# Order of TensorE's small groups between the projection groups: x turned right behind the scores, two block states in one place

## Chip, cores and metric

The kernel runs on one core of a Trainium2 chip. The metric is the device time of one execution in microseconds (us); three runs of the kernel before are shown, and one execution of it was profiled.

## What is computed

The reference normalises x (32 sequences of 512 tokens, 256 channels) and adds to it a selective state-space layer and a mixture of experts with one expert per token:

```
xn = _layernorm(x)
x_in, z = split(xn @ W_in.T)                  # 512 channels each
xc = silu(causal_conv(x_in, 4 taps) + conv_b)
B, C, dt = xc @ W_x.T  (64, 64, 1);  dt = softplus(dt);  A = -exp(A_log)
h = exp(A*dt) * h + x_t (B_t*dt);  y_t = h C_t          # scan over 512 tokens, 64 states
out_ssm = ((y + xc*D) * silu(z)) @ W_out.T
sel = argmax(softmax(xn @ gate_w + gate_b))             # 8 experts
out = x + out_ssm + (xn @ expert_w[sel] + expert_b[sel])
```

## The kernel before

The 32 sequences are worked on as 16 pairs; the two sequences of a pair are called ab = 0 and 1 in the code. The scan is done in four blocks of 128 tokens (KB = 4). Within a block, seven levels of scores (function `scores`, 64 by 64 products of decayed keys and queries, tile `cb` into PSUM tile `level`) are masked by VectorE into the matrix `gm`; between blocks a state `hst` is carried. Then y is a product of `gm` with the turned x (`xct`), plus a product of `cb` with the carried state.

Each engine runs a list of steps written out by hand. `step(n, do_ab, do_cd)` does the first half of the work (turning and projecting x, convolution, B, C, dt, router) for pair m = n + 1 and the second half (scores, states, y, output product) for pair n. There are 17 steps: n = -1 does the first half alone, n = 0 to 14 do both, n = 15 the second half alone. Steps 1 to 12 are six rounds of a loop of two steps. Afterwards a tail gathers tokens by expert, multiplies them by the expert's matrix and scatters the result to the output.

TensorE's order in a step that does both halves: `scores` of level 0; four times x of pair m turned (`turn_x`, L394) around four groups `turn_xc` of the first sequence of pair n (L465); then 16 projection groups `project(m, u)` for u = 0 to 15 (L414, six matmuls of 512 columns each, in the type fp32r, into four PSUM banks `yout0`, `yout1`, `proj0`, `proj1` in turn), and between them, by tables of u, the small groups of pair n. These are: `scores` of level 1 to 6 at u = 0, 2, 4, 6, 8, 10 (`SCORES_AT`; 8 matmuls, each two passes of fp32, that use 64 rows of the array, L476); `turn_xc` of the second sequence (four transposes of 128 by 128 of xc into a stage bank, L465) at the u's of `TURN_AT`; `turn_keys` at u = 12 (three transposes, L484); and `block_state` 0, 1, 2 (two matmuls of 512 columns in two passes of fp32, one on either half of the array's columns, L493). Behind u = 15 stands `products_y` (L510 with `gm`, L517 with `hst`), then the router's logits (L437), the second half of `products_y`, B, C and dt (L428), transposes (L444, L451) and the output product `product_out` (L537).

ScalarE copies every stage bank out: `xct_copy` for a turned block, `state_copy` for a block state, both through `staged` (L633), in an order of its own that uses the same tables of u. Beside these it copies each projection group: for even u a scaled copy into `xc` (L651), for odd u `gz` (L648), and silu in place (L658). There are two stage banks, used in turn, so a group waits until the group two before it in that list has been copied out. VectorE masks the levels (L835), decays keys (L958), does the three further taps of each convolution (L814) and carries the states (`carry_states`, L966), which needs `state_copy` 1 and 2; `products_y` needs the carried states for its last part, and for its banks 2 and 3 the convolution of u = 14 and the ScalarE copy of u = 15.

Of the kernel before, what the change touches and what calls it, by code (L numbers as in the profile page):

```python
# [38 lines left out]
LEV = LEVELS  # L39
KQ = LEVELS + 1  # L40
SCORES_AT = {2 * (l - 1): l for l in range(1, LEVELS)}
TURN_AT = {1: 0, 3: 1, 5: 2, 7: 3}
STATES = KB - 1
STATE_AT = 12
TOT_AT = [2 * L - (2 * L >> l) for l in range(LEVELS + 1)]
YOUT = 2 * CD + 4
SOFTPLUS = 14
# [52 lines left out]
def after(eng, sem, value):  # L100

    if not isinstance(value, int) or value > 0:
        eng.wait_ge(sem, value)
# [21 lines left out]
def mamba_moe(nc, x, w_in, w_x, w_out, conv, a_row, gate_w, gate_b, ew, eb, mask, ident_d, upper_d,  # L125
# [13 lines left out]
    with ExitStack() as ctx:  # L139
# [223 lines left out]
        def _(pe):  # L363
# [18 lines left out]
            def turn_x(m, ab, k):  # L382

                u = ab * KD + k
                if u == 0:
                    after(pe, xn_ready, m.count(1, 1))
                if u < 2:
                    unit_done(m.plus(-1), 4 * CD - 2 + u)
                    after(pe, yout_done, m.plus(-2).count(YOUT, 2 * CD))
                else:  # L390
                    after(pe, proj_done, m.count(DONE, u - 1))
                ps = proj_bank[u % 2]
                for j in range(KB):
                    ins = pe.transpose(ps[:, j * P:(j + 1) * P], xn[m.par][:, ab * KB + j, k * P:(k + 1) * P], ident[:, :])  # L394
                ins.then_inc(proj_full, 1)
# [72 lines left out]
            def scores(n, l):  # L468

                after(pe, kq_ready, n.count(KQ, l + 1))  # L470
                after(pe, level_done, n.count(LEV, l))
                for j in range(KB):
                    for ab in range(2):
                        left, q = (cb[ab * DS:(ab + 1) * DS, t, j * P:(j + 1) * P] for t in (1, 0))
                        right = q.rearrange("p (g t h) -> p g t h", t=2, h=1 << l)[:, :, 1, :]
                        ins = pe.matmul(level_bank[ab][:, j * P:j * P + P // 2], left, right, start=True, stop=True)  # L476
                ins.then_inc(level_full, 1)
# [9 lines left out]
            def block_state(n, j):  # L487

                if j == 0:
                    after(pe, stage_copied, n.count(STAGE, C_BK + 1))  # L490
                ps = stage.begin(n, STAGE, C_ST + j)
                for ab in range(2):
                    ins = pe.matmul(ps[ab * DS:(ab + 1) * DS, :], bkt[:, j * P + ab * DS:j * P + (ab + 1) * DS],  # L493
                                    xct[:, ab, j, :], start=True, stop=True)
                ins.then_inc(stage_full, 1)
# [46 lines left out]
            def step(n, do_ab, do_cd):  # L542
                m = n.plus(1)
                if do_cd:
                    scores(n, 0)
                if do_ab:
                    turn_x(m, 0, 0), turn_x(m, 0, 1)
                if do_cd:
                    for j in range(KB):
                        turn_xc(n, 0, j)  # L550
                if do_ab:
                    turn_x(m, 1, 0), turn_x(m, 1, 1)
                for u in range(16):
                    if do_ab:
                        project(m, u)
                    if do_cd and u in SCORES_AT:
                        scores(n, SCORES_AT[u])
                    if do_cd and u in TURN_AT:
                        turn_xc(n, 1, TURN_AT[u])
                    if do_cd and u == STATE_AT:  # L560
                        turn_keys(n)
                    if do_cd and u > STATE_AT:
                        block_state(n, u - STATE_AT - 1)
                if do_cd:
                    products_y(n, 0, do_ab)
                if do_ab:
                    logits(m, 0), logits(m, 1)
                if do_cd:
                    products_y(n, 1, do_ab)
                if do_ab:  # L570
                    for g in range(3):
                        token_products(m, g)
                if do_ab:
                    after(pe, stage_copied, m.count(STAGE, B_BC + 3))
                    turn_states(m, B_CT, bc[:, 1, :, :])
                    turn_logits(m)
                if do_cd:
                    product_out(n, 0)
                if do_ab:
                    after(pe, bdt_ready, m.count(1, 1))  # L580
                    turn_states(m, B_BT, bdt)
                    after(pe, dta_ready, m.count(1, 1))
                    turn_states(m, B_DT, dta)
                if do_cd:
                    product_out(n, 1), product_out(n, 2)
                if do_ab:
                    rank(m)
                if do_cd:
                    product_out(n, 3)
# [40 lines left out]
        def _(act):  # L630
# [4 lines left out]
            def bank(pair, k):  # L635
                return stage_bank[(pair.off * STAGE + k) % 2]
# [41 lines left out]
            def state_copy(n, j):  # L678
                staged(n, C_ST + j, hst[:, j, :], bank(n, C_ST + j)[:, :])
# [17 lines left out]
            def step(n, do_ab, do_cd):  # L697
                m = n.plus(1)
                if do_ab:
                    high_part(m, 0), high_part(m, 1)  # L700
                if do_cd:
                    for j in range(KB):
                        xct_copy(n, 0, j)
                if do_ab:
                    high_part(m, 2), high_part(m, 3)
                for u in range(16):
                    if do_ab:
                        units(m, [u])
                    if do_cd and u in TURN_AT:
                        xct_copy(n, 1, TURN_AT[u])  # L710
                    if do_cd and u == STATE_AT:
                        staged(n, C_BK, bkt[:, :], bank(n, C_BK)[:, 0:STATES * P])
                    if do_cd and u > STATE_AT:
                        state_copy(n, u - STATE_AT - 1)
                if do_ab:
                    for v in range(2 * CD):
                        if X_UNIT[v] > 15 - LAG:
                            silu_x(m, v)
                    switch_table(ACT.Exp)
                w = 2 * DS + 1  # L720
                if do_ab:

                    after(act, bdtc_ready, m.plus(-1).count(1, 1))
                    for ab in range(2):
                        staged(m, B_LOGIT + ab, lgt[:, ab, :], bank(m, B_LOGIT + ab)[0:LOW + E, :], ACT.Identity, bias=gb[:, :])
                if do_cd:
                    for v in range(4):
                        gated_high(n, v)
                for g in range(3):
                    if do_ab:  # L730
                        nq = min(3, QB - 3 * g)
                        after(act, stage_full, m.count(STAGE, B_BC + g + 1))
                        ps = bank(m, B_BC + g)[:, 0:nq * w].rearrange("p (q n) -> p q n", n=w)
                        for t in range(2):
                            act.activation(bc[:, t, 3 * g:3 * g + nq, :], ps[:, :, t * DS:(t + 1) * DS], ACT.Copy)
                        act.activation(raw_dt[:, 3 * g:3 * g + nq], ps[:, :, 2 * DS], ACT.Copy).then_inc(stage_copied, 1)
                    if do_cd:
                        gated_high(n, 4 + g)
                if do_cd:
                    gated_high(n, 7)  # L740
                if do_ab:
                    after(act, softplus_step, m.count(SOFTPLUS, 1))
                    act.activation(sp[1][:, :], sp[0][:, :], ACT.Exp).then_inc(exp_ready, 1)
                if do_ab:

                    after(act, yout_full, m.plus(-1).count(YOUT, 2 * CD))
                    staged(m, B_CT, cb[:, 0, :], bank(m, B_CT)[:, :])
                    staged(m, B_LGT, lg[:, :, :], bank(m, B_LGT)[:, 0:QB * E].rearrange("p (q e) -> p q e", e=E))
                    staged(m, B_BT, cb[:, 1, :], bank(m, B_BT)[:, :])
                    staged(m, B_DT, tots[:, 0:L], bank(m, B_DT)[:, :], ACT.Exp)  # L750
                if do_ab:
                    switch_table(ACT.Silu)
                    staged(m, B_RANK, rk[:, :], bank(m, B_RANK)[:, 0:2 * E])
                    clear_gm(m)
# [486 lines left out]
```

## Time and profile before

| | |
|---|---|
| runs shown | 1566.64, 1568.05, 1572.24 us; median 1568.05 |
| the profiled execution | 1569.2 us |
| its span, first to last instruction | 1567.4 us |
| mean granted TensorE clock | 0.946 of full speed |
| TensorE matmul busy | 1429.4 us (91% of the span), 10112 instructions |
| TensorE weight load busy | 1200.2 us (77%) |
| VectorE busy | 1154.0 us (74%) |
| ScalarE busy | 675.0 us (43%) |
| GpSimd busy | 530.0 us (34%) |
| the chain that ended last | TensorE 79%, issue 9%, VectorE 5%, ScalarE 3% |

The span is the time from the first to the last instruction on the core; the execution's own time lies 1.8 us above it. The page of the profile gives busy time for each engine; the timeline gives an instruction's start and duration, with the idle time of the engine before it and what ended that idle time in brackets. Matmuls overlap one another, so what a group costs is read from starts: from the start of one group to the start of the next.

### The profile page before, as it was taken

What the parts mean: (1) busy time and instruction counts of PE and PEld (TensorE: products, weight loads), DVE (VectorE), ACT (ScalarE), POOL (GpSimd) and SP (SyncE); (2) the same over time, 40 slices, a digit from 0 to 9 for tenths busy, and PEclk for the clock granted to TensorE, in tenths of its full rate; (3) what the DMA queues carried; (4) which work ended last, traced back from release to release, by engine and by line L of the source; (5) the groups of instructions that cost most, each with busy time, mean ns of one, the idle gap of its engine ahead of it and who ended that gap; (6) DMA issues with size and microseconds to landing.
All of it is one profiled execution on the core that took longest, in us unless ns stands there. A gap on an engine that the chain in (4) does not pass through costs nothing.

```text
span 1567.4 us, 31909 instructions
## 1 busy us (share of the span) xinstructions
PE 1429.4 (91%) x10112; PEld 1200.2 (77%) x10113; DVE 1154.0 (74%) x2497; ACT 675.0 (43%) x1372; POOL 530.0 (34%) x595
## 2 busy tenths in 40 slices
PE   5699999999999999999999999999999967777876
PEld 4679797879797979797879797979797846566664
DVE  6678787878787878787878787878787745555543
ACT  4454545454535453545454535454545411122221
POOL 0303232322322232223232323232323271665555
PEclk9799999999999999999999999999999959888888
DMA  4010202020302030203030302030302062777775
GB/s 142 17 38 15 95 15 95 19 91 8 102 12 98 8 102 13 98 4 106 9 102 8 102 11 100 5 105 7 102 8 75 12 211 68 233 225 226 226 223 168
DMA packets 97421, 129.49 MB, mean 83 GB/s; under 512 B 12864, under 2 KB 84035, under 8 KB 97156
## 3 DMA queue, kind: packets, MB, share of 16 engines
q1 hardware_dynamic: 77604, 74.85, 15.7%
q0 software_dynamic: 19680, 52.79, 9.3%
q8 instruction: 89, 1.46, 0.4%
q14 instruction: 48, 0.39, 0.1%
HBM read 74.83 MB, written 53.81 MB: 82 GB/s over the span
## 4 chain that ended last, share of the span: by engine, by line
PE 79%; issue 9%; DVE 5%; ACT 3%; POOL 2%; DMA 1%; SPq 1%; DVEq 0%; POOLq 0%; ACTq 0%
PE proj L414 12%; PE yout L537 11%; PE yout L414 11%; PE level L476 8%; PE stage L428 6%; PE yout L624 5%; PE stage L493 3%; PE stage L465 3%; PE yout L510 3%; PE level L624 3%; PE proj L510 3%; PE proj L394 2%; PE stage L437 2%; PE yout L517 1%; PE stage L444 1%
## 5 line engine op out<-in xcount | busy, mean ns | idle before, releaser
L814 DVE SCALAR_TENSOR_TENSOR xc<-proj,convs,xc 128x511 f32<-128x511 f32 (+2 forms) x192 | 143.3, 746 | 39.0 <-ACT xc L651 34.4
L1194 POOL DMA_INDIRECT out_x<-xc,pos x136 | 135.2, 994 | 100.6 <-DVE pos L1099 61.0
L1138 POOL DMA_INDIRECT xs_dram<-xn,pos x128 | 130.6, 1020 | 109.1 <-DVE pos L943 75.0
L537 PE MATMUL yout<-wout_hi,gy_hi 128*128 128x256 f32 x512 | 155.1, 303 | 8.1 <-DVE gy_lo L861 8.1
L476 PEld LDWEIGHTS level<-cb 64*128 64x128 f32 x1792 | 115.3, 197 | 60.0 <-issue 53.6
L476 PE MATMUL level<-cb 64*128 64x64 f32 x1792 | 130.9, 288 | 23.4 <-DVE gm L835 15.0
L814 DVE SCALAR_TENSOR_TENSOR xc<-yout,convs,xc 128x511 f32<-128x511 f32 (+2 forms) x192 | 143.1, 745 | 10.6 <-ACT xc L651 6.1
L537 PE MATMUL yout<-wout_hi,gy_lo 128*128 128x256 f32 x512 | 150.8, 295 | 0.0
L537 PE MATMUL yout<-wout_lo,gy_hi 128*128 128x256 f32 x512 | 150.6, 294 | 0.0
L958 DVE TENSOR_TENSOR cb<-cb,tots 128x512 f32<-128x512 f32 x112 | 77.8, 694 | 98.8 <-PE level L476 98.8
L1138 POOL DMA_INDIRECT rs_dram<-res,pos x128 | 125.1, 977 | 66.2 <-issue 37.8
L1113 POOL TENSOR_SCALAR var_eps<-mv 128x8 f32<-128x8 f32 x16 | 3.9, 241 | 423.3 <-DVE mv L788 423.3
L775 ACT ACTIVATE xc<-proj 128x256 f32<-128x256 f32 x136 | 50.6, 383 | 196.7 <-PE proj L608 195.6
L1120 POOL TENSOR_TENSOR bdt<-bc,sp 128x512 f32<-128x512 f32 x16 | 24.8, 1548 | 302.7 <-DVE sp L898 302.7
L428 PE MATMUL stage<-wx,xc 128*128 128x129 f32 x1024 | 120.2, 278 | 2.8 <-ACT lgt L633 2.8
L428 PEld LDWEIGHTS stage<-wx,xc 128*128 128x128 f32 x1024 | 117.2, 193 | 5.0 <-issue 3.2
L861 DVE TENSOR_TENSOR gy_lo<-gz,gy_hi 128x512 fp32r<-128x512 f32 x128 | 97.9, 786 | 26.9 <-ACT gy_hi L672 26.8
L414 PE MATMUL proj<-xt_hi,win_hi 128*128 128x512 f32 x256 | 111.3, 435 | 0.0
L414 PE MATMUL yout<-xt_hi,win_hi 128*128 128x512 f32 x256 | 111.3, 435 | 0.0
L537 PEld LDWEIGHTS yout<-wout_hi,gy_hi 128*128 128x128 f32 x512 | 103.6, 202 | 8.5 <-issue 8.2
L537 PEld LDWEIGHTS yout<-wout_hi,gy_lo 128*128 128x128 f32 x512 | 103.8, 203 | 0.0
L537 PEld LDWEIGHTS yout<-wout_lo,gy_hi 128*128 128x128 f32 x512 | 103.8, 203 | 0.0
(167 smaller groups left out, 3483.5 us busy)
## 6 DMA issues: line engine op xcount, KB each, us to landing
xn<-xs_dram SPq DMA_DIRECT2D x136, 128.5 KB, 3.0
xc<-rs_dram SPq DMA_DIRECT2D x136, 128.0 KB, 3.1
xn<-in_x SPq DMA_DIRECT2D x16, 1024.0 KB, 8.1
res<-in_x SPq DMA_DIRECT2D x16, 1024.0 KB, 5.8
out_x<-xc,pos POOLq DMA_INDIRECT x136, 3.4
xs_dram<-xn,pos POOLq DMA_INDIRECT x128
rs_dram<-res,pos POOLq DMA_INDIRECT x128, 2.4
xc<-in_ew SPq DMA_DIRECT2D x1, 2048.0 KB, 18.4
```

The costliest lines, as they stand in the source:

```text
L414: ins = pe.matmul(ps[:, :], wi[:, k, w], xi[:, k, ab, :], start=(n == 0), stop=(n == 3 * KD - 1))
L428: ins = pe.matmul(ps[:, s * w:(s + 1) * w], blk(xc[m.par], ab, j)[:, c, :], wx[:, c, :], start=(c == 0), stop=(c == CD - 1))
L476: ins = pe.matmul(level_bank[ab][:, j * P:j * P + P // 2], left, right, start=True, stop=True)
L510: pe.matmul(unit_bank[v][:, j * P:(j + 1) * P], xct[:, ab, j, c * P:(c + 1) * P], gm[:, ab, j * P:(j + 1) * P], start=(j == 0), stop=False ...
L537: ins = pe.matmul(ps[:, s * DM:(s + 1) * DM], g[:, c, :], w[:, c, :], start=(k == 0), stop=(k == 3 * CD - 1))
L624: ins = pe.matmul(py[:, 0:DM], xt_t[r % 2][:, k * P:(k + 1) * P], ew_sb[:, bass.ds(col[r] + k * DM, DM)], start=(k == 0), stop=(k == KD - 1))
L775: act.activation(xt_t[r % 2], proj_bank[r % 2][:, 0:DM], ACT.Copy).then_inc(t_copied, 1)
L814: ins = dve.scalar_tensor_tensor(out_c[:, s:L], unit_bank[u % 4][:, 0:L - s], convs[:, c, DC - 1 - s:DC - s], out_c[:, s:L], ALU.mult, ALU ...
L861: dve.tensor_tensor(gy_lo[n.par][:, c, ab, :], g, gy_hi[n.par][:, c, ab, :].bitcast(F32), ALU.subtract).then_inc(gated, 1)
L958: dve.tensor_tensor(grown, grown, other, ALU.mult).then_inc(kq_ready, 1)
L1138: pool.indirect_dma_start(dst, bass.IndirectOffsetOnAxis(ap=pos[pair.par][:, q:q + 1], axis=0), rows_sb[:, q, :], None).then_inc(sent, 16)
L1194: pool.indirect_dma_start(out[:, :], bass.IndirectOffsetOnAxis(ap=tok_i[r], axis=0), rs_t[r], None, bounds_check=T - 1, oob_is_err=False). ...
```

## The change

Three tables change, and with them the lists of TensorE and ScalarE alike. The second sequence's x is turned one projection group earlier, directly behind the scores of a level, where before a projection group stood between them. The third block state (number 2) moves ahead of projection group 15, directly behind the second (number 1). What each group computes is the same, and so is the number of instructions.

```
-TURN_AT = {1: 0, 3: 1, 5: 2, 7: 3}
+TURN_AT = {0: 0, 2: 1, 4: 2, 6: 3}
 STATES = KB - 1
-STATE_AT = 12
+KEYS_AT = 12
+STATES_AT = {13: (0,), 14: (1, 2)}
...
                     if do_cd and u in TURN_AT:
                         turn_xc(n, 1, TURN_AT[u])
-                    if do_cd and u == STATE_AT:
+                    if do_cd and u == KEYS_AT:
                         turn_keys(n)
-                    if do_cd and u > STATE_AT:
-                        block_state(n, u - STATE_AT - 1)
+                    if do_cd and u in STATES_AT:
+                        for j in STATES_AT[u]:
+                            block_state(n, j)
...
                     if do_cd and u in TURN_AT:
                         xct_copy(n, 1, TURN_AT[u])
-                    if do_cd and u == STATE_AT:
+                    if do_cd and u == KEYS_AT:
                         staged(n, C_BK, bkt[:, :], bank(n, C_BK)[:, 0:STATES * P])
-                    if do_cd and u > STATE_AT:
-                        state_copy(n, u - STATE_AT - 1)
+                    if do_cd and u in STATES_AT:
+                        for j in STATES_AT[u]:
+                            state_copy(n, j)
```

TensorE's list in a step of the loop, from the end of projection group 0, before the change (L414 is a projection matmul, L476 the scores, L465 the turned x; L103 are register instructions that work out what a wait waits for):

```order
L414 MATMUL yout0<-xt_hi,win_lo 128x512
L103 REGISTER_ALU x2
L476 MATMUL level<-cb 128x64 x8
L103 REGISTER_ALU
L414 MATMUL yout1<-xt_hi,win_hi 128x512
L414 MATMUL yout1<-xt_lo,win_hi 128x512
L414 MATMUL yout1<-xt_hi,win_lo 128x512
L414 MATMUL yout1<-xt_hi,win_hi 128x512
L414 MATMUL yout1<-xt_lo,win_hi 128x512
L414 MATMUL yout1<-xt_hi,win_lo 128x512
L103 REGISTER_ALU
L465 MATMUL stage0<-ident,xc1 128x128 x4
```

The same place on TensorE after the change, where all line numbers are one higher:

```order
L415 MATMUL yout0<-xt_hi,win_lo 128x512
L104 REGISTER_ALU x2
L477 MATMUL level<-cb 128x64 x8
L104 REGISTER_ALU
L466 MATMUL stage0<-ident,xc1 128x128 x4
L104 REGISTER_ALU
L415 MATMUL yout1<-xt_hi,win_hi 128x512
L415 MATMUL yout1<-xt_lo,win_hi 128x512
```

The four transposes moved ahead of the six matmuls of the next projection group; this comes four times in a step.

TensorE's list from the end of projection group 14 (bank `proj0`) to the first product of y, before the change (L493 is a block state, L510 a product of y):

```order
L414 MATMUL proj0<-xt_hi,win_lo 128x512
L493 MATMUL stage0<-xct,bkt 64x512 x2
L103 REGISTER_ALU
L414 MATMUL proj1<-xt_hi,win_hi 128x512
L414 MATMUL proj1<-xt_lo,win_hi 128x512
L414 MATMUL proj1<-xt_hi,win_lo 128x512
L414 MATMUL proj1<-xt_hi,win_hi 128x512
L414 MATMUL proj1<-xt_lo,win_hi 128x512
L414 MATMUL proj1<-xt_hi,win_lo 128x512
L103 REGISTER_ALU
L493 MATMUL stage1<-xct,bkt 64x512 x2
L103 REGISTER_ALU x2
```

And after the change:

```order
L415 MATMUL proj0<-xt_hi,win_lo 128x512
L494 MATMUL stage0<-xct,bkt 64x512 x2
L104 REGISTER_ALU
L494 MATMUL stage1<-xct,bkt 64x512 x2
L104 REGISTER_ALU
L415 MATMUL proj1<-xt_hi,win_hi 128x512
L415 MATMUL proj1<-xt_lo,win_hi 128x512
L415 MATMUL proj1<-xt_hi,win_lo 128x512
L415 MATMUL proj1<-xt_hi,win_hi 128x512
L415 MATMUL proj1<-xt_lo,win_hi 128x512
L415 MATMUL proj1<-xt_hi,win_lo 128x512
L104 REGISTER_ALU x2
```

The last block state moved ahead of projection group 15, so the first product of y now stands directly behind a projection group. ScalarE's list moves in the same way: the copy of a turned block stands ahead of the `gz` copy of the next group instead of behind it, and the copy of state 2 ahead of the `gz` copy of group 15. VectorE, GpSimd and SyncE have the lists that they had.

## Rows read from the trace of the kernel before

**Rows 1.** Busy time by stretch: three whole steps, and the stretch that holds rows 7.

```profile
core 0: us, PE busy (x) PEld busy (x) DVE busy (x) ACT busy (x) POOL busy (x), PEclk, DMA share, GB/s
781.38:858.44 77.06, 75.31 (x582) 63.56 (x582) 63.05 (x126) 38.56 (x77) 22.18 (x26) 1.00 0.17 56
1093.63:1171.27 77.64, 76.64 (x582) 65.08 (x581) 63.73 (x127) 38.45 (x77) 23.88 (x28) 0.98 0.16 55
466.55:544.70 78.15, 76.75 (x581) 64.92 (x581) 63.13 (x126) 38.88 (x77) 22.07 (x26) 0.98 0.16 55
...
1284.00:1291.00 7.00, 6.20 (x16) 1.77 (x16) 1.56 (x3) 1.68 (x3) 4.82 (x6) 0.52 1.01 354
```

**Rows 2.** What PE waited for: us in total, times, longest us.

```profile
PE stage L444 <- ACT raw_dt L736: 10.5, 16, 0.7
PE stage L444 <- POOL bdt L1120: 5.0, 7, 2.0
```

**Rows 3.** Timeline of PE: start us, us, instruction; projection groups 0 to 2.

```profile
631.68 0.40 PE L414 MATMUL yout<-xt_hi,win_lo 128*128 128x512 f32 x1
632.01 1.11 PE L476 MATMUL level<-cb 64*128 64x64 f32 x16
633.05 0.50 PE L414 MATMUL yout<-xt_hi,win_hi 128*128 128x512 f32 x1
633.39 0.40 PE L414 MATMUL yout<-xt_lo,win_hi 128*128 128x512 f32 x1
...
634.32 0.39 PE L414 MATMUL yout<-xt_hi,win_lo 128*128 128x512 f32 x1
634.55 0.60 PE L465 MATMUL stage<-ident,xc 128*128 128x128 f32 x4
634.90 0.48 PE L414 MATMUL proj<-xt_hi,win_hi 128*128 128x512 f32 x1
635.22 0.40 PE L414 MATMUL proj<-xt_lo,win_hi 128*128 128x512 f32 x1
```

**Rows 4.** Timeline of PE at a step's start: level-0 scores, then transposes directly behind.

```profile
703.09 1.11 PE L476 MATMUL level<-cb 64*128 64x64 f32 x16
704.13 1.09 PE L394 MATMUL proj<-ident,xn 128*128 128x128 f32 x8
705.06 1.04 PE L465 MATMUL stage<-ident,xc 128*128 128x128 f32 x8
```

**Rows 5.** Timeline of PE: states 1 and 2 around group 15, then y.

```profile
662.36 1.08 PE L493 MATMUL stage<-xct,bkt 128*64 128x512 f32 x4
663.37 0.50 PE L414 MATMUL proj<-xt_hi,win_hi 128*128 128x512 f32 x1
...
664.62 0.40 PE L414 MATMUL proj<-xt_hi,win_lo 128*128 128x512 f32 x1
664.95 1.08 PE L493 MATMUL stage<-xct,bkt 128*64 128x512 f32 x4
665.96 2.05 PE L510 MATMUL yout<-gm,xct 128*128 128x128 f32 x16
667.85 1.95 PE L510 MATMUL proj<-gm,xct 128*128 128x128 f32 x16
```

**Rows 6.** Timeline of PE: the second half's products of y, behind the logits.

```profile
673.24 1.95 PE L510 MATMUL yout<-gm,xct 128*128 128x128 f32 x16
```

**Rows 7.** Timeline of PE in step 15: three block states in one place.

```profile
1285.70 5.29 PE L493 MATMUL stage<-xct,bkt 128*64 128x512 f32 x12 [0.58 <-ACT bkt L633]
1290.92 2.05 PE L510 MATMUL yout<-gm,xct 128*128 128x128 f32 x16
```

**Rows 8.** Timeline of DVE and ACT beside rows 5, with idle time before.

```profile
663.27 2.32 DVE L814 SCALAR_TENSOR_TENSOR xc<-proj,convs,xc 128x511 f32<-128x511 f32 x3 [2.20 <-ACT xc L651]
666.79 0.75 DVE L966 SCALAR_TENSOR_TENSOR hst<-hst,tots 128x512 f32<-128x512 f32 x1 [0.54 <-ACT hst L633]
...
660.87 0.60 ACT L633 ACTIVATE hst<-stage 128x512 f32<-128x512 f32 x1 [0.60 <-PE stage L493]
665.06 0.60 ACT L648 ACTIVATE gz<-proj 128x512 f32<-128x512 f32 x1 [0.81 <-PE proj L414]
```

## Prediction

> **What bounds the kernel now.** I read the busy time by stretch first, one step at a time [rows 1]. A step that does both halves takes 77 to 80 us. In the shortest kind, 77.06 us long and at full granted clock throughout, TensorE has matmuls in flight for 75.31 us, VectorE is busy for 63.05 and ScalarE for 38.56. So TensorE sets the length of these steps, and only what shortens TensorE's own list, or makes it wait less, can shorten them. What TensorE waits for comes second [rows 2]: the two waits that return in every step or nearly so are the transpose of C behind ScalarE's copy of dt (10.5 us over 16 steps) and that of B times dt behind GpSimd (5.0 us, 7 times). Both stand behind the second half of the products of y, far from the places that change, and both start from TensorE's own earlier work, so they move with it. No wait in the projection stretch comes near them. What is left to gain lies between instructions: the starts in the timeline [rows 3 to 6], read as distances.
>
> Two of the step lengths in [rows 1] differ by the clock alone. In the 77.64 us step the granted clock (2.4 GHz else) falls to its lower level, 1.2 GHz, once, in the output products behind the 0.7 us wait for dt; in the 78.15 us step it falls behind the gap that ends a round of the loop. I price such falls by length: 0.6 us (77.64 less 77.06) and 1.1 us (78.15 less 77.06) each.
>
> **Part 1: x turned right behind the scores.** Undisturbed projection matmuls start 0.23 us apart (from 633.39 to 634.32 are four such distances [rows 3]). A group put between them costs more than its own work, since its neighbours start late. Scores: from the last matmul ahead of them (631.68) to the second behind them (633.39) is 1.71 us. Their parts are 0.33 to the first score, 1.04 to the next projection matmul, 0.34 to the one after. Less the two plain distances (0.46) they cost 1.25. The four transposes: from 634.32 to 635.22 is 0.90, in parts 0.23, 0.35, 0.32, so they cost 0.44, which is four transposes at 0.11 (eight in a row take 0.93 with 0.05 of entry [rows 4]) and almost nothing for entry and exit. Apart, the pair costs 1.69.
>
> Behind the change the order is projection, scores, transposes, projection. The transition from scores to transposes stands in the trace once a step, at level 0 [rows 4]: 1.04 from the scores' start to the first transpose, the same as to a projection matmul, and the first eight transposes are busy for 1.09 us where the next eight take 1.04, so the first one behind scores costs 0.05 more. Then the transposes' own 0.35 and the 0.32 behind them follow as before. The sum is 0.33 + 1.04 + 0.35 + 0.05 + 0.32, less 0.46, that is 1.63 to 1.64. The 0.11 by which the second projection matmul behind scores is late (0.34 against 0.23) is gone, and 0.05 of it comes back in the transposes. **Saving: 0.055 us** a pair, four pairs in each of the 15 steps that project: 60 x 0.055 = 3.3 us.
>
> Bounds: nothing at least, should the transposes behind levels 1 to 6 (whose moving columns are read in strides) start as late as projection matmuls do; at most the whole 0.11, so 6.6 us.
>
> **Part 2: block states 1 and 2 in one place.** Before the change [rows 5]: 0.33 to enter (as for scores), 1.01 from the state's start to projection 15, 0.34 for its second matmul; then again 0.33 and 1.01, now to the first product of y. That product's second matmul is late too: the sixteen behind the state are busy for 2.05 us, those behind other 512-column matmuls for 1.95 [rows 6], which is 0.10. Sum 3.12, beyond what projection 15 takes itself. After the change the parts are: 0.33 in, two states back to back, 0.34 for the second matmul of projection 15, 0.23 from its last matmul to y (as to a transpose [rows 3]), no 0.10.
>
> What two adjoining states take is shown only in step 15, where nothing is projected [rows 7]: from 1285.70 to 1290.92 three states take 5.22 us, and the granted clock there is 0.52, its lower level [rows 1]. A state is two passes over 512 columns. At the full clock one alone takes 1.01, so of 5.22 us six passes plus one entry and exit of 0.10 make 0.853 a pass, 0.427 at twice the clock, and 2 x 0.427 + 0.15 = 1.01 agrees. The added state then costs 0.854: the pair takes 1.86. Sum after: 0.33 + 1.86 + 0.34 + 0.23 = 2.76. **Saving: 0.35 us** a step (0.36 less the rounding of the rows), 15 x 0.35 = 5.3 us. Step 15 had its states together already and gains nothing.
>
> Bounds: at least 0.20 a step (the pair taking 2.02, as two apart, of which the removed entry stays gained) or 3.0 us; at most 0.41 (half of rows 7's 5.22 taken whole, 1.81 for the pair) or 6.2 us. I take 0.35, since it uses both the full-clock row and the slow one.
>
> **What moves besides, costed at nothing, and its cover.** ScalarE now copies the turned block ahead of `gz`. The transposes end about 0.5 us before the following projection group has its last matmul, and the copy takes 0.6, so `gz` starts when its group is done, as before. The stage bank that a turn needs was read out a turn earlier, over 3 us before. State 2 needs its bank free of state 0, whose copy ends at 661.5 [rows 8], where the new state 2 starts at about 663.2. ScalarE copies state 2 before the `gz` of group 15 (0.60 us, at 665.06 now [rows 8]), whose group ends some 0.9 us later than before; so that copy ends at about 666.5. Bank 3 of `products_y` waits for it and is filled from about 668.1; bank 2 needs the convolution that ends at 665.6 [rows 8] and is filled from 667.5 (667.85 now [rows 5]). Covered by 1.6 and 1.9 us. If the former cover went, TensorE would wait by as much as the copy is late.
>
> VectorE gains: it waits 0.54 us for state 2's copy [rows 8], which now comes more than 1 us earlier, so its carry and statistics end ahead of the first product of y instead of just behind it. Loads and scatters have no step moved across them; TensorE's register instructions stay as many.
>
> **The sum.** 3.3 + 5.3 = 8.6 us off. Against the profiled execution, 1569.2 (span 1567.4), this is 1560.6. That execution stands 1.15 above the median of the runs shown, 1568.05, and for the median I forecast **1559.5 us**, 0.55% less. A measurement of this kernel can tell about 0.5% (7.8 us) from no change, so the forecast lies just past that mark.
>
> Here a rule of the Trainium skill gives another sum. TensorEngine Tiling (Array Packing), Key Properties, says that changing the tiling mode drains the array. Scores use 64 rows, states 64 columns, transposes and projections the full array; by that rule alone the number of mode changes falls in part 2 only, and part 1 is worth nothing. The trace agrees that each way in and out has a price, but shows two that are unlike: 0.11 for a projection's second matmul behind scores, 0.05 for a transpose's.
>
> **Rivals.**
> 1. *Only the states gain.* The late start behind scores is the price of leaving them, whoever follows. Then 5.3 us: 1562.8. For it: the 1.04 from scores is the same for both followers. Against it: 0.05 in [rows 4] is half of 0.11. It is what the drain rule above would have.
> 2. *More than the sum.* The upper bounds, 6.6 + 6.2 = 12.8 us: 1555.3. VectorE's earlier carry may let it run ahead where it is close behind TensorE; the busy times in [rows 1] say that it has room already.
> 3. *Given back behind.* A later meeting of engines has its own pace, and the wait for GpSimd's product [rows 2] grows by what TensorE is early: about 1568. Against it: that product starts from copies of TensorE's own sums, and moves with them.
> 4. *Slower.* The changed places, scores and transposes together with no projection between them, are a stretch in which the clock falls to 1.2 GHz once in each step. The price by the step lengths in [rows 1] is 1.1 us, or up to 1.6 where no wait behind takes part of it (0.02 of a 78 us step at lower clock): 15 x 1.1 to 15 x 1.6 is 16 to 24 us, less 8.6, so 1576 to 1584, say 1580. It decides from some 8 such falls on, where the gain is used up. For it: falls stand at both places where TensorE has small work or a gap. Against it: step 781.38 holds level-0 scores with 32 transposes behind them and has the clock at 1.00 to the end.
>
> The Trainium skill bears on the fourth: TensorE: Matmul & The Clock Gate, Part 4 (PE-mode transpose), says that transposes do not engage the full clock. By it the pairs would lower the clock, to 1580 or above. The trace does not agree for runs this short: transposes at 0.11 us, and the step of 77.06 us at full clock.
>
> That the change does not do what it says is excluded by the two lists.
>
> **How the numbers follow.** Forecast 0.60; rival 1 0.17; rival 2 0.10; rival 3 0.08; rival 4 0.05. Inside the forecast the falls of the clock add a spread: shorter steps meet them elsewhere, and two or three more or fewer of them (0.6 to 1.1 us each) are 3 us either way. The forecast is only 0.8 us past the 7.8 us mark, so I give 0.36 of its 0.60 to faster and 0.24 to same. Rival 1 gives 0.03 to faster and 0.14 to same, rival 2 all to faster, rival 3 all to same, rival 4 all to slower: 0.49, 0.46, 0.05. The range runs from 1554.0 (12.8 off and a fall or two fewer) to 1568.0 (3.0 off, the lower bound, and 3 us of falls); it leaves out rival 4 and the tails.
>
> **What would show it.** In the profile after: scores start, 1.04 us on a transpose, 0.40 on the next projection matmul, 0.32 on its second; states 1 and 2 as one group with 1.86 us to projection 15; the products of y behind it busy for 1.95 instead of 2.05; steps at full clock of 76.5 us in place of 77.06; no VectorE wait before the second carry. Part 1 is wrong if the pair of scores and transposes still costs 1.69, part 2 if two states take 2.02. The whole is wrong if TensorE has a new wait behind ScalarE in the projection stretch, or if the number of falls of the clock changes by more than three.

## The result, and the profile after

| | before | changed |
|---|---|---|
| first set of runs (4 and 4) | 1569.98 us median, 1566.64 to 1572.24 | 1555.92 us median, 1553.49 to 1556.93 |
| ratio, 95% interval | | 0.991, 0.9885 to 0.9935 |
| all runs of this study (69 and 17) | 1568.05 us median, 1562.82 to 1572.24 | 1556.93 us median, 1552.68 to 1564.49 |
| profiled execution | 1569.2 us, span 1567.4 | 1553.49 us, span 1551.6 |

The time is 14.1 us lower by the medians of the first set and 11.1 us (0.71%) by those of all runs. The forecast was 1559.5, in a range of 1554.0 to 1568.0.

Busy time by stretch in the changed kernel, for whole steps as in [rows 1]: two without a fall of the clock and one with a fall in its output products.

```profile
150.17:226.64 76.47, 74.70 (x582) 63.71 (x582) 63.89 (x127) 39.06 (x77) 23.86 (x27) 1.00 0.17 56
1085.41:1161.52 76.11, 74.71 (x582) 63.70 (x581) 63.84 (x127) 38.97 (x77) 23.79 (x27) 1.00 0.17 56
...
851.77:930.64 78.87, 76.11 (x583) 65.23 (x582) 64.48 (x129) 38.98 (x77) 24.99 (x29) 0.98 0.17 56
```

The first is the one to hold beside the 77.06 us of [rows 1]: 0.59 us less, in the same code of the loop and at full clock. The second belongs to a step written out behind the loop. The third also contains the gap at the end of a round of the loop.

What TensorE waited for at the places of [rows 2]:

```profile
PE stage L445 <- ACT raw_dt L739: 10.5, 16, 0.7
PE stage L445 <- POOL bdt L1123: 5.7, 9, 2.0
```

The first is unchanged. The second grew by 0.7 us over the whole span in this profile. In the two later profiles of the changed kernel it is 5.4 and 4.5 us against the 5.0 before, so nothing was given back there that can be told from no change.

TensorE's timeline at the first changed place, which answers to [rows 3]:

```profile
702.68 0.40 PE L415 MATMUL yout<-xt_hi,win_lo 128*128 128x512 f32 x1
703.01 1.11 PE L477 MATMUL level<-cb 64*128 64x64 f32 x16
704.05 0.66 PE L466 MATMUL stage<-ident,xc 128*128 128x128 f32 x4
704.46 0.48 PE L415 MATMUL yout<-xt_hi,win_hi 128*128 128x512 f32 x1
704.78 0.40 PE L415 MATMUL yout<-xt_lo,win_hi 128*128 128x512 f32 x1
```

The distances are 0.33, 1.04, 0.41, 0.32: 2.10 us from the last projection matmul ahead to the second behind. Less two plain distances of 0.23 that is 1.64 for the pair, where apart they cost 1.69.

The second changed place, which answers to [rows 5]:

```profile
732.78 0.39 PE L415 MATMUL proj<-xt_hi,win_lo 128*128 128x512 f32 x1
733.10 1.94 PE L494 MATMUL stage<-xct,bkt 128*64 128x512 f32 x8
734.97 0.51 PE L415 MATMUL proj<-xt_hi,win_hi 128*128 128x512 f32 x1
735.31 0.40 PE L415 MATMUL proj<-xt_lo,win_hi 128*128 128x512 f32 x1
...
736.24 0.39 PE L415 MATMUL proj<-xt_hi,win_lo 128*128 128x512 f32 x1
736.47 1.95 PE L511 MATMUL yout<-gm,xct 128*128 128x128 f32 x16
```

Two states take 1.87 us to the next projection matmul, the first product of y starts 0.23 behind the last projection matmul, and its sixteen matmuls are busy for 1.95 instead of 2.05.

VectorE and ScalarE beside it, which answer to [rows 8]:

```profile
734.02 2.32 DVE L817 SCALAR_TENSOR_TENSOR xc<-proj,convs,xc 128x511 f32<-128x511 f32 x3 [2.19 <-ACT xc L653]
736.25 1.53 DVE L969 SCALAR_TENSOR_TENSOR hst<-hst,tots 128x512 f32<-128x512 f32 x2
...
736.67 0.60 ACT L650 ACTIVATE gz<-proj 128x512 f32<-128x512 f32 x1 [0.99 <-PE proj L415]
```

The two carries of the state follow each other without the 0.54 us of idle time between them. The `gz` copy of group 15 ends at 737.3; its bank is filled from about 739.

The place of one small gain is not in any list of waits. Ahead of the first block state the distance is larger than ahead of the others:

```profile
729.97 0.40 PE L415 MATMUL yout<-xt_hi,win_lo 128*128 128x512 f32 x1
730.50 1.08 PE L494 MATMUL stage<-xct,bkt 128*64 128x512 f32 x4
```

It is 0.53 here where an undisturbed entry takes 0.33; in the kernel before it is 0.51 on average over the 14 steps, so it was there already. The state waits for ScalarE's copy of the keys, which ends at 730.37, and since the projection matmul ahead of it is in flight for 0.40, only 0.13 of the distance lies outside a matmul, and the timeline marks no idle time.

### The profile page after: what moved, and what is told of

It is laid out like the page before. It is cut to its first block, busy times and chain, and to the rows that moved or that the text cites. A ratio compares the mean times of both kernels' runs of the same rounds, so it can differ in the third digit from the quotient of the medians.

```text
span 1551.6 us, 31909 instructions
## 1 busy us (share of the span) xinstructions
PE 1409.9 (91%) x10112; PEld 1194.2 (77%) x10113; DVE 1155.5 (74%) x2497; ACT 682.2 (44%) x1372; POOL 530.9 (34%) x595
## 4 chain that ended last, share of the span: by engine, by line
PE 75%; issue 10%; DVE 6%; ACT 3%; DMA 2%; POOL 2%; SPq 1%; DVEq 0%; POOLq 0%; ACTq 0%
PE proj L415 12%; PE yout L538 11%; PE yout L415 10%; PE level L477 8%; PE stage L429 6%; PE yout L626 4%; PE stage L466 4%; PE stage L494 3%; PE yout L511 3%; PE proj L511 3%; PE level L626 3%; PE proj L395 2%; PE stage L438 2%; PE yout L518 1%; PE stage L445 1%
## 5 line engine op out<-in xcount | busy, mean ns | idle before, releaser
L415 PE MATMUL yout<-xt_hi,win_hi 128*128 128x512 f32 x256 | 108.0, 422 | 0.0
L415 PE MATMUL proj<-xt_hi,win_hi 128*128 128x512 f32 x256 | 107.9, 421 | 0.0
```

What stands on the lines that cost most here:

```text
L415: ins = pe.matmul(ps[:, :], wi[:, k, w], xi[:, k, ab, :], start=(n == 0), stop=(n == 3 * KD - 1))
```

## The experiments

The texts put on record ahead of the runs name rival accounts with letters. Theory A is that the gain is work between groups alone, and that each part keeps its own; theory B, that the parts help one another; theory C, that what is left over comes from where the falls of the clock lie; theory D, that the new order itself makes falls rarer or waits shorter, beyond its work.

The main reading of each run is one sum: the time from the scores of level 1 to the transpose of C (the first transpose behind the B, C and dt products), added over the 14 steps 1 to 14 of a profile. Both ends are starts of groups in TensorE's timeline, and the granted clock is 1.00 from one to the other in all 14 steps of every profile, so the sum holds work and short waits alone. By 14 it gives a step, and times 15 the whole, since step 0 has the same order.

| kernel | sum over 14 steps | a step against before | times 15 | measured against before, same set |
|---|---|---|---|---|
| before | 762.98 | | | |
| changed (`after`, `after_again`, `after_third`) | 754.58, 754.45, 754.47 | -0.60 | -9.1 | -14.1, -11.3, -11.0 |
| turns_only | 759.25 | -0.27 | -4.0 | -3.6 |
| states_only | 758.13 | -0.35 | -5.2 | -4.9 |
| before_later | 762.93 | 0.00 | +1.6, once | +0.4 |
| after_later | 754.52 | -0.60 | -9.1 + 1.6 | -11.7 |
| before_longer | 764.91 | +0.14 | +2.1 | +2.8 |
| after_longer | 759.48 | -0.25 | -3.8 | -3.5 |
| three_states, three_again | 749.91, 749.92 | -0.93 | -14.0 | -10.5, -11.2 |
| three_early | 747.68 | -1.09 | -16.4 | -15.8 |
| late_pair | 751.49 | -0.82 | -12.3 | -11.1 |

The stretch in step 12 of four kernels, by the columns of [rows 1]; the second number is its length. Before:

```profile
1023.46:1077.99 54.53, 53.72 (x403) 43.43 (x402) 44.24 (x76) 27.22 (x52) 12.90 (x13) 1.00 0.20 68
```

Turns only:

```profile
1018.92:1073.17 54.25, 53.44 (x402) 43.43 (x402) 44.25 (x76) 27.69 (x52) 12.81 (x13) 1.00 0.21 69
```

States only:

```profile
1016.14:1070.31 54.17, 53.38 (x403) 43.58 (x402) 44.26 (x76) 27.25 (x52) 12.91 (x13) 1.00 0.21 69
```

The whole change:

```profile
1014.91:1068.84 53.93, 53.12 (x403) 43.59 (x402) 44.28 (x76) 27.71 (x52) 12.87 (x13) 1.00 0.21 69
```

All four at full clock: 0.28, 0.36 and 0.60 us less than before, and 0.28 + 0.36 is 0.64 against 0.60 for both, or 0.61 by the sums over 14 steps. The parts add.

**Each part alone**, `turns_only`:

```
-TURN_AT = {1: 0, 3: 1, 5: 2, 7: 3}
+TURN_AT = {0: 0, 2: 1, 4: 2, 6: 3}
```

> Only the turned x stands behind the scores; the block states stay where they were. Theory A (the savings are the transitions between groups, and each part keeps its own): the first scores of level 1 to the first of level 6 and on to the keys is 0.26 us shorter than in the kernel before, the products of y behind the states are as late as before, and the whole is 60 x 0.065 = 3.9 us shorter, plus or minus some 3 us for where the clock falls. Theory B (the parts help one another, since only both together shorten the waits behind): clearly less than 3.9 us, near nothing. Theory C (part of the 14 us measured for the whole change comes from where the falls of the clock lie, in the steps and in the tail over the tiles of the experts): the steps show 0.26 us each, and the rest of the difference is in whole falls of the clock.

Measured: 1563.97 against 1567.54 us, ratio 0.997 (0.9954 to 0.9985).

`states_only`:

```
-STATE_AT = 12
+KEYS_AT = 12
+STATES_AT = {13: (0,), 14: (1, 2)}
...
```

> Only block states 1 and 2 stand together. Theory A: from the first block state to the logits a step is 0.32 us shorter than before, nothing is gained ahead of it, and the whole is 15 x 0.32 = 4.8 us shorter, plus or minus 3 us for falls of the clock. Theory B: near nothing. Theory C: 0.32 us in each step, and the rest in falls of the clock, in the tail too, where this part changes no instruction.

Measured: 1562.64 against 1567.54 us, ratio 0.9972 (0.9957 to 0.9988). The expectations named 0.26 and 0.32 us a step; the sums give 0.27 and 0.35. Each part keeps its own saving, as theory A has it; theory B falls. Theory C is taken up with the sum, below.

**A shift once, and the same step length again.** `before_later` and `after_later` repeat the transposes of the keys in step 0 (the same data into the same bank); `times` is 1 + AGAIN in step 0 and 1 in all others:

```
+AGAIN = 5
...
-                for j in range(STATES):
+                for j in list(range(STATES)) * times:
```

> The kernel before, with the three transposes of the keys done six times over in the first full step, which moves all that follows by 15 x 0.11 = 1.6 us once. Theory A (the time is work and waits only): 1.6 us slower than the kernel before. Theory C (what is left over is where the falls of the clock lie): the moved steps meet the falls elsewhere, so the time differs from 1.6 us slower by several us in either direction, with the difference in the number of falls in the steps and in the length of the tail.

> The changed kernel, with the same 1.6 us put in once in the first full step. Theory A: 1.6 us above the changed kernel, so 12.5 us below the kernel before. Theory C: the 5 us by which the change gained more than its 15 x 0.58 = 8.7 us are not its own; with the falls of the clock moved, it comes out anywhere from 4 to 13 us below the kernel before, with steps at full clock that are 0.58 us shorter as before.

Measured: `before_later` 1567.99 against 1567.54, ratio 1.0012 (0.9996 to 1.0028); `after_later` 1555.83 against 1567.54, ratio 0.9932 (0.991 to 0.9953). The sums over 14 steps are the same as without the shift to 0.06 us in 763. `before_later` is as its work has it within the interval. `after_later` stands 11.7 us below the kernel before, where its work, 9.1 less and 1.6 more, gives 7.5: the surplus over the work is still there after the shift, so it is not tied to one alignment.

`after_longer` and `before_longer` put 5 and 3 such transposes into each of the 15 steps (`again` is AGAIN there, which is 3 in `before_longer`):

```
+AGAIN = 5
...
-                for j in range(STATES):
+                for j in [k % STATES for k in range(again)] + list(range(STATES)):
```

> The changed order, but each of the 15 projecting steps has five more of the keys' transposes (5 x 0.11 = 0.55 us), so a step is as long as in the kernel before (0.58 given, 0.55 taken). Theory A: 15 x 0.03 = 0.5 us below the kernel before. Theory C in the form that the length of the step decides how many falls it meets: the same as the kernel before within 1 us, falls included. Theory D (the new order itself makes falls rarer or waits shorter, beyond its 8.7 us): it keeps some 3 us and comes out at 1563 to 1565.

> The kernel before, with three more of the keys' transposes in each projecting step, 15 x 0.33 = 4.9 us of work. Theory A: 4.9 us above the kernel before. Theory C: another number of falls in the steps makes it differ from that by some us, in either direction; a value of 4 to 6 us would say that the length of a step is worth no more than itself.

Measured: `after_longer` 1564.93 against 1568.39, ratio 0.9978 (0.9965 to 0.9991); `before_longer` 1571.23 against 1568.39, ratio 1.0019 (1.0005 to 1.0033). Five transposes made the step 0.35 us longer, not 0.55, and three 0.14, not 0.33: 0.2 us is missing in both, as much as the first state waits for the copied keys; in `after_longer` its entry takes 0.33 instead of 0.53. With what the steps then really take (-3.8 and +2.1), both times agree with theory A, and after_longer's 1564.93 proves nothing for theory D, though it lies in the band named for it.

**The changed kernel again**, in two later sets:

> The changed kernel once more, beside the two that follow. Theory A (work between groups alone): 8.7 us below the kernel before. Theory C (the shorter step also meets fewer falls of the clock): 11 to 13 us below it, and in its steps two to three falls fewer, as in the first profile of it.

> The changed kernel beside the three others. 9.1 us of work less than the kernel before, 10 to 12 us in all as in the two sets so far, against 9.1 if the surplus was chance.

Measured: 1557.08 against 1568.39, ratio 0.9938 (0.9915 to 0.996), and 1557.67 against 1568.68, ratio 0.9933 (0.9918 to 0.9949). Its three profiles have the same work and differ by 11 us. Steps 1 to 14, and the rest from the last scores of level 0 to the last matmul, in the first profile of it:

```profile
150.17:1237.65 1087.48, 1060.47 (x8136) 906.99 (x8135) 888.75 (x1753) 547.55 (x1078) 328.04 (x377) 0.98 0.16 55
1237.65:1543.20 305.55, 227.32 (x1184) 182.78 (x1183) 156.48 (x499) 62.55 (x156) 172.02 (x175) 0.85 0.66 204
```

And in the profile of after_third:

```profile
149.79:1243.12 1093.33, 1066.38 (x8135) 913.16 (x8134) 888.81 (x1753) 547.53 (x1078) 327.33 (x377) 0.98 0.16 54
1243.12:1554.39 311.27, 233.54 (x1183) 188.23 (x1183) 156.00 (x499) 62.52 (x156) 172.09 (x175) 0.83 0.65 200
```

Two executions of one program: 5.8 us more in the steps and 5.7 more in what follows, where the clock granted is 0.83 instead of 0.85. Over the span the clock is 0.951 in the one and 0.944 in the other, and the spans are 1551.6 and 1562.6 us. So one execution is no measure of this change, and the difference of the first two medians, of 4 runs each, was 3 us larger than that of all runs.

**Three states in one place**, `three_states` and `three_again` (the same kernel twice):

```
-STATES_AT = {13: (0,), 14: (1, 2)}
+STATES_AT = {14: (0, 1, 2)}
```

> All three block states behind projection group 14. By the same arithmetic a second adjoining state saves 0.33 us a step once more (its own entry and exit of 0.33 + 0.15 and the late matmul behind it, for 0.15), and the first state's wait of 0.19 us for the copied keys goes, since a projection group more stands between: 0.5 us x 15 = 7.8 us below the changed kernel, near 1548. Rival: the third state must wait until ScalarE has copied the first out of its stage bank, behind the scaled copy and the silu of group 14; that wait is 0.15 to 0.5 us a step, which leaves 0 to 5 us, and the timeline then shows a gap ahead of the third state.

> The three states together once more: 4.6 us of work saved against the changed kernel were seen in its steps, but none in its median. If that was chance of seven runs, this comes out 3 to 6 us below the changed kernel; if not (rival F), within 2 us of it, with a longer stretch behind the transpose of C or a longer tail.

Measured: 1557.94 against 1568.39, ratio 0.9945 (0.9926 to 0.9964); 1557.52 against 1568.68, ratio 0.993 (0.9913 to 0.9947). TensorE's and ScalarE's timeline in `three_states`:

```profile
570.23 3.02 PE L494 MATMUL stage<-xct,bkt 128*64 128x512 f32 x12
573.18 0.51 PE L415 MATMUL proj<-xt_hi,win_hi 128*128 128x512 f32 x1
...
570.33 0.78 ACT L653 ACTIVATE xc<-proj,convs 128x512 f32<-128x512 f32 x1 [0.78 <-PE proj L415]
571.01 0.62 ACT L660 ACTIVATE xc<-xc 128x512 f32<-128x512 f32 x1
571.53 1.27 ACT L635 ACTIVATE hst<-stage 128x512 f32<-128x512 f32 x2
```

The group takes 2.95 us, 0.22 more than 1.87 and another 0.86: the third state waits until ScalarE, behind a silu, has copied the first. The saving in the stretch is 0.33 us a step, not 0.5, as the rival named there says, and the median shows nothing of it, twice. In the profile of three_again the 14 steps took 1089.02 us, though their stretches of work took 749.92. The rest, 339.1 us, is 6.2 more than in the first profile of the changed kernel (332.9), and three of those steps hold a longer fall of the clock behind the stretch. The price of falls can be read from the same piece of three steps, from the transpose of C to the next scores of level 0, in `three_again`:

```profile
679.56:695.41 15.85, 15.25 (x126) 14.70 (x126) 14.56 (x46) 7.20 (x18) 5.71 (x9) 1.00 0.01 2
523.56:540.12 16.56, 16.56 (x126) 16.19 (x126) 14.64 (x46) 7.21 (x18) 5.70 (x9) 0.90 0.01 1
835.60:853.70 18.10, 18.10 (x127) 17.74 (x127) 14.54 (x46) 7.21 (x18) 5.69 (x10) 0.81 0.00 1
```

A fall costs 0.7 us there and a longer one 2.2. In steps 1 to 14 three_again has three longer falls and three_states two, and the three profiles of the changed kernel have none, none and two. In the profile of three_states, the fastest of its runs, steps 1 to 14 took 1083.0 us against 1087.5 in the first profile of the changed kernel, which is what the stretches gave. Over all runs the mean granted clock is 0.9446 and 0.9450 in the two sets of three states and 0.9486 in the changed kernel: what the stretches gave went with the clock. That the new place of the states brings the falls on is not shown.

`three_early` lets ScalarE copy state 0 ahead of that silu:

```
-STATES_AT = {13: (0,), 14: (1, 2)}
+STATES_AT = {14: (0, 1, 2)}
...
+                    if between:
+                        between()
...
+                    early = do_ab and do_cd and u == 14
                     if do_ab:
-                        units(m, [u])
+                        units(m, [u], (lambda: state_copy(n, 0)) if early else None)
...
-                        for j in STATES_AT[u]:
+                        for j in STATES_AT[u][1 if early else 0:]:
```

`between` is called between the scaled copy of group 14 and the silu.

> All three block states behind projection group 14, and ScalarE copies state 0 out ahead of the silu of group 12 instead of behind it. Theory E (the third state waited for its stage bank, 0.23 us inside the group in the profile of the three states together): the group takes 2.72 us instead of 2.95, the steps are 0.33 + 0.23 = 0.56 us shorter than in the changed kernel, and the time is 8 us below that of the changed kernel, if the falls of the clock stay as they were. Rival F (what the falls of the clock and the tail do outweighs such savings from here on): the work from the first scores to the transpose of C is 0.56 us shorter, but the time is less than 4 us below the changed kernel's.

TensorE's timeline at the group of three states in `three_early`:

```profile
571.44 2.85 PE L494 MATMUL stage<-xct,bkt 128*64 128x512 f32 x12
574.22 0.50 PE L415 MATMUL proj<-xt_hi,win_hi 128*128 128x512 f32 x1
```

Measured: 1552.88 against 1568.68, ratio 0.9897 (0.9876 to 0.9918). The group takes 2.78 us, the stretch is 0.49 us shorter a step than in the changed kernel, which is 7.3 us in all, and the median is 4.8 us below that of the changed kernel in the same set. Theory E there had named 2.72 us for the group, 0.56 us a step and 8 us in all, so its mechanism is borne out and each saving is somewhat smaller than it has it; rival F, less than 4 us below the changed kernel, is not borne out. `three_early` is faster than the kernel before and the changed one; how much of the 7.3 us its runs keep, six of them do not tell.

`late_pair` puts the pair first:

```
-STATES_AT = {13: (0,), 14: (1, 2)}
+STATES_AT = {14: (0, 1), 15: (2,)}
```

> Block states 0 and 1 behind group 14 and state 2 behind group 15: as many groups of states as in the changed kernel, but the first no longer waits 0.19 us for the copied keys. By the distances: 0.19 us a step less, 2.9 us below the changed kernel; the late second matmul moves from group 15 to the first product of y (0.10 for 0.11), which is nothing. Rival: state 2 right ahead of y makes the carried state late, TensorE waits for VectorE ahead of the products with the carried state, and the gain is gone; the timeline would show a gap there.

Measured: 1557.57 against 1568.68, ratio 0.9943 (0.9915 to 0.9971). The stretch is 0.21 us a step shorter than in the changed kernel, for 0.19 expected, with no gap ahead of the products with the carried state. The median does not show these 3 us: its seven runs lie from 1551.84 to 1566.02, too wide for it.

## Why the prediction was right or wrong

- **What bounds the steps**: right. TensorE's distances decided, and every us taken from them showed in the steps' length. **That no wait in the projection stretch comes near** was wrong in one place: the first block state waited 0.2 us in each step for the copied keys. The list of waits hides it behind a matmul still in flight. It did not touch this change, and showed when padding vanished in it.
- **Part 1, 0.055 us a pair**: the transitions came out as said (1.04, 0.41, 0.32), and the pair at 1.64 for 1.69. Over the steps the part is worth 0.27 us, or 0.067 a pair. The 0.01 more a pair stands in no transition, but in the plain distances behind: averaged over the 56 pairs of a profile, nine of them are 0.2315 us each in the kernel before and 0.2298 in turns_only, 0.015 a pair.
- **Part 2, 0.35 us**: right, 0.35 by the sum over 14 steps. Half of the slow pass of [rows 7] gave the fast one: 1.87 for 1.86.
- **What was costed at nothing**: the copies of ScalarE were covered, no new wait came in the projection stretch, and VectorE's wait of 0.54 us went. The working had the transposes ending about 0.5 us before the last matmul of the group behind; with the transposes now ahead of all six, they end at 704.71 and the last of the six starts near 705.7, so the cover of `gz` is larger than was written.
- **The sum, 8.6 us**: 9.1 by the stretches, so it was 0.5 too small, and part 1 is the term that was mis-sized, 4.0 for 3.3. What was measured over all runs is 11.1 us by the medians and 10.6 by the means, 2.0 and 1.5 more than 9.1. A single run spreads by 2.4 to 2.8 us (standard deviation of the 69 and of the 17), so the difference of the means is uncertain by 0.7 at one standard error (the root of 2.4 x 2.4 / 69 + 2.8 x 2.8 / 17).
- **The surplus of some 2 us** is not work. Where no fall lies in it, the piece of an odd step behind the stretch takes 15.85 to 15.87 us in before and 15.84 to 15.87 in the changed kernel's three profiles (steps 1 to 11). Outside the stretches, steps 1 to 14 took 335.0 and 334.7 us in before and before_later, 332.9, 333.2 and 333.5 in the changed kernel, after_later and after_again, and 338.9 in after_third. The lower clock stood in steps 1 to 14 for 44.4 us in both of the first two, for 34.1, 37.5 and 37.5 in the next three, and for 47.8 in after_third: it goes up and down with the rest.
- **The surplus goes with the granted clock** of the runs that were not profiled too. It is 0.9467 in the mean of 65 runs of the kernel before and 0.9486 in that of the changed kernel's 17, a difference of some three standard errors (0.0006). Within either kernel a run with 0.001 more clock is 1.0 to 1.1 us shorter, so 0.0019 goes with 2 us. Other kernels bear it out by their means: after_later, at 0.9507, gained 3.9 us more than its work, and three_states and three_again, at 0.9446 and 0.9450, gained 4.1 and 3.3 less than theirs; late_pair, 2.9 less at 0.9464 with seven widely spread runs, fits less well. So theory C has the surplus right. The new order by itself does not carry it, as theory D would have it: after_longer keeps the order in steps 0.35 us longer, and has no surplus and a clock of 0.9472. Why the changed kernel meets fewer falls, and three states in one place more, no run here shows. The prediction allowed 3 us either way for falls.
- **The number of falls**: in steps 1 to 14 there are 12 falls in the profile before, one of them a longer one, and 10 in the first profile after. That is within the three that the prediction allowed.
- **What was lucky**: the first set's 1555.92 stands 3.6 us from the forecast and 0.6 from rival 2's 1555.3. That the falls of the clock took the side of the gain is not in the working; the range held the result by the room left for the bounds of both parts and for falls, and neither part used its room. A fall's price, put at 0.6 to 1.1 us, is 0.7 for the common kind and 2.2 for the longer kind, which the prediction did not have.
- **Rival 1** (only the states gain): fell, by turns_only. Moving the transposes left the number of changes between 64 rows and the full array as it was, and saved 0.27 us a step. The Trainium skill, TensorEngine Tiling (Array Packing), Key Properties, says that changing the tiling mode drains TensorE; by that rule alone this part was worth nothing, and with rival 1 that sum fell.
- **Rival 2** (more than the sum): the result is above the sum, but not by this rival's mechanism: part 1 stands at 0.067 us with 0.11 as its bound, and part 2 at 0.35 with 0.41.
- **Rival 3** (given back behind): fell. The wait for GpSimd was 5.7, 5.4 and 4.5 us in the changed kernel's three profiles against 5.0, and the piece behind the stretch is as long as before where the clock is full.
- **Rival 4** (slower by the clock): fell. Scores and transposes together ran at a granted clock of 1.00 in all 14 stretches of every profile. The Trainium skill, TensorE: Matmul & The Clock Gate, Part 4 (PE-mode transpose), says that the full clock does not engage for transposes; the traces here do not agree for runs as short as these four.
- **Which side of 0.5%**: I gave 0.49 to more than that. The forecast stood 0.8 us past the mark by its own sum; the result is 0.71% over all runs, and of that some 0.13% (2.0 us) is the surplus that goes with the clock. By its work of 9.1 us alone it would stand at 0.58%, past the mark by 1.3 us.

## What to carry to other kernels

Where TensorE is the bound, the price of a small group is read as distances between starts, from the last undisturbed matmul ahead to the second one behind; in this kernel it paid to join groups that disturb their neighbours, and to put what disturbs little (transposes) behind what disturbs more. Such a gain of a few tenths of a us a step is smaller than the spread of a run, so sum a stretch that no fall of the clock touches over all steps of a profile: three profiles agreed to 0.13 us in 754 where their spans differed by 11. And hold the mean granted clock of the runs beside their times, since a part of a difference can be the clock's. Padding that does not lengthen the step by its own time points to a wait, though no list may show it.

## What the runs showed of the hardware

- Behind score matmuls of 64 rows the second 512-column projection matmul starts 0.11 us late (0.34 for 0.23). When four transposes of 128 columns follow first, they take 0.41 us for 0.35 to the next projection matmul, and its second starts 0.32 later, as behind transposes alone.
- One fp32 block state takes 1.01 us to the next group's start at 2.4 GHz and two adjoining ones 1.87, so the second costs 0.86. At 1.2 GHz three took 5.22 [rows 7].
- The same program gave profiles with a mean granted clock of 0.944 and 0.951, and spans of 1562.6 and 1551.6 us.
- In a piece of the step with the output products, 15.85 us long at full clock, a fall to the lower clock costs 0.7 us (0.90 granted over the piece) and a longer one 2.2 us (0.81 granted).
